# Three small moves on TensorE and VectorE in a recommendation tower: ones products at the start, other banks in the second turn, a later norm

### Which function is being tuned?

```python
h = gelu(_ln(x @ W1.T + b1, g, be)); s = (h @ W2.T + b2).reshape(B, 4, 512)   # twice: sr, si
out_r, out_i = attention(sr, si)
attn_r = out_r @ Wo_r.T + bo_r
attn_i = out_i @ Wo_i.T + bo_i
R = einsum('bnd,ned->bne', attn_r, int_Wr) - einsum('bnd,ned->bne', attn_i, int_Wi)
I = einsum('bnd,ned->bne', attn_r, int_Wi) + einsum('bnd,ned->bne', attn_i, int_Wr)
f = cos(arctan2(I_i*R_j - R_i*I_j, R_i*R_j + I_i*I_j)) * strength
sup_r = einsum('bijd,bjd->bd', f, R); sup_i = einsum('bijd,bjd->bd', f, I)
norm = sqrt(sum(sup_r**2 + sup_i**2) + 1e-08)
mr, mi = measurement products of sup_r / norm, sup_i / norm
y = tower(concat(gelu(_ln(sqrt(mr**2 + mi**2) @ post_W.T + post_b)), x))
```

### What was edited?

TensorE starts with 20 matmuls of a 128 x 128 tile of equal constants with itself, into a bank that is overwritten later. In turn 1 alone, the first part of the output projection goes into banks 4 to 7, and ScalarE reads it from there; its wait becomes one for the last turned copy of the attention output (bank 7), and the wait for `ri_ready` moves to the second part, where the wait for `a_ready` stood. In turn 1 alone, VectorE runs `norm` after `cross` and `parts` of the fourth interaction.

```diff
+WARM = 20
         def tensor(pe):
             pe.wait_ge(consts, 2)
+
+            for k in range(WARM):
+                pe.matmul(mean_bank[:, 0:P], ones[:, :], ones[:, :], start=True, stop=True)
             for ph in PHASES:
...
+        def out_bank(i, part, mt):
+
+            return bank[4 + mt] if (i, part) == (1, 0) else bank[mt]
+
...
-                act.activation(a_t[:, part, mt, :], bank[j % 4][:, :], ACT.Identity,
+                act.activation(a_t[:, part, mt, :], out_bank(i, part, mt)[:, :], ACT.Identity,
                                bias=cols[:, BO_R + part, mt:mt + 1]).then_inc(S["a_ready"], 1)
...
                 if over:
                     superpose(i - 1, 1)
+                if i > 1:
                     norm(i - 1)
                 cross(i, 3)
                 parts(i, 3)
+                if i == 1:
+                    norm(i - 1)
...
-                if e == 0 and part:
+                if (i, part, e) == (1, 0, 0):
+                    pe.wait_ge(S["t_copied"], TURNED * NT)
+                elif (i, part, e) == (1, 1, 0):
+                    pe.wait_ge(S["ri_ready"], N * i)
+                elif e == 0 and part:
                     pe.wait_ge(S["a_ready"], 8 * i + DT)
...
-                            mm = pe.matmul(bank[mt][:, :], w[:, a_, half, mt * P:(mt + 1) * P], o[:, b_, half, :],
+                            mm = pe.matmul(out_bank(i, part, mt)[:, :], w[:, a_, half, mt * P:(mt + 1) * P], o[:, b_, half, :],
```

### Where does the old version spend its time?

One profiled execution on the slowest core, in us unless ns is written; L12 is line 12 of the kernel. 1 busy time (PEld: TensorE's weight loads), 2 busy tenths in 40 slices (PEclk: granted clock), 3 DMA queues, 4 the chain that ended last, 5 costly groups with the idle time before them and its releaser, 6 DMA issues.

```text
span 2891.8 us, 33369 instructions
## 1 busy us (share of the span) xinstructions
PE 2843.7 (98%) x11856; PEld 2192.7 (76%) x11856; DVE 1788.1 (62%) x2619; ACT 1170.4 (40%) x1808; POOL 31.8 (1%) x42
## 2 busy tenths in 40 slices
PE   8999999999999999999999999999999999999988
PEld 7888878888888888887888888888875555666645
DVE  5655653456434564443426777788776878778884
ACT  4434433344323443253335555555543222333332
POOL 0000000000000000000030000000000000000000
PEclk9999999999999999999999999999999999999999
DMA  7962235522344223467882322232257788888897
GB/s 291 381 221 90 102 110 177 170 95 102 117 152 133 92 102 125 151 217 247 287 329 70 117 78 83 100 104 103 102 203 288 274 333 315 318 330 316 317 361 289
DMA packets 186584, 563.37 MB, mean 195 GB/s; under 512 B 13424, under 2 KB 87280, under 8 KB 137072
## 3 DMA queue, kind: packets, MB, share of 16 engines
q1 hardware_dynamic: 117008, 526.79, 50.1%
q10 hardware_dynamic: 68448, 35.14, 4.1%
q0 software_dynamic: 1024, 0.07, 0.0%
HBM read 452.37 MB, written 109.58 MB: 194 GB/s over the span
## 4 chain that ended last, share of the span: by engine, by line
PE 90%; DVE 4%; DMA 3%; ACT 3%; issue 1%; SPq 0%; ACTq 0%; DVEq 0%
PE bank L826 47%; PE bank L1905 11%; PE bank L1836 11%; PE bank L1852 5%; PE bank L1928 5%; PE bank L1865 4%; PE bank L1989 2%; ACT k_st L1120 1%; DMA ring_f<-wf 1%; PE bank L2047 1%; PE bank L1879 1%; DMA w_raw<-w2r 1%; PE bank L787 1%; DVE work L1418 1%; PE bank L1807 1%
## 5 line engine op out<-in xcount | busy, mean ns | idle before, releaser
L643 DVE TENSOR_TENSOR w_lo<-w_raw,w_hi 128x512 fp32r<-128x512 f32 x536 | 363.7, 690 | 691.4 <-ACT w_hi L498 690.3
L498 ACT CAST w_hi<-w_raw 128x512 fp32r<-128x512 f32 x536 | 324.3, 617 | 410.0 <-PE bank L826 167.6
L826 PE MATMUL bank<-h_hi,w_hi 128*128 128x512 f32 x1024 | 402.7, 393 | 4.5 <-DVE w_lo L643 4.2
L826 PE MATMUL bank<-h_lo,w_hi 128*128 128x512 f32 x1024 | 399.6, 390 | 0.0
L826 PE MATMUL bank<-h_hi,w_lo 128*128 128x512 f32 x1024 | 399.5, 390 | 0.0
L826 PE MATMUL bank<-x_hi,w_hi 128*128 128x512 f32 x992 | 386.4, 390 | 1.1 <-DVE w_lo L643 0.9
L826 PE MATMUL bank<-x_hi,w_lo 128*128 128x512 f32 x992 | 385.9, 389 | 0.0
L826 PE MATMUL bank<-x_lo,w_hi 128*128 128x512 f32 x992 | 385.9, 389 | 0.0
L1836 PE MATMUL bank<-s_in,w_qk 128*128 128x512 f32 x1536 | 368.1, 395 | 0.0
L1905 PE MATMUL bank<-ring_f,a_t 128*128 128x512 f32 x768 | 337.0, 592 | 0.3 <-DMA ring_f<-wf 0.3
L1836 PEld LDWEIGHTS bank<-s_in,w_qk 128*128 128x128 f32 x1536 | 285.8, 188 | 58.1
(11 more groups left out here) (209 smaller groups left out, 3371.2 us busy)
## 6 DMA issues: line engine op xcount, KB each, us to landing
ring_f<-wf SPq DMA_DIRECT2D x80, 1024.0 KB, 6.8
ring_r<-wmeas SPq DMA_DIRECT2D x48, 1024.0 KB, 5.4
w_raw<-w1i SPq DMA_DIRECT2D x32, 1024.0 KB, 4.8
w_raw<-w2r SPq DMA_DIRECT2D x32, 1024.0 KB, 5.4
s<-stage ACTq DMA_DIRECT2D x128, 256.0 KB, 4.5
w_raw<-w2i SPq DMA_DIRECT2D x32, 1024.0 KB, 5.8
s_in<-s SPq DMA_DIRECT2D x32, 1024.0 KB, 7.5
o<-o_stage SPq DMA_DIRECT2D x64, 512.0 KB, 3.0
```

Of the source, the lines that this page charges most:

```text
L498: act.copy(w_hi[:, q, :], w_raw[:, slot, q * QC:(q + 1) * QC]).then_inc(wh_ready, 1)
L643: dve.tensor_tensor(w_lo[:, q, :], w_raw[:, slot, q * QC:(q + 1) * QC], w_hi[:, q, :], ALU.subtract).then_inc(wl_ready, 1)
L826: mm = pe.matmul(out, a_, b_, start=(kt == 0 and k == 0), stop=(kt == KT - 1 and k == 2))
```

### How fast was the old version?

| | |
|---|---|
| time, median of 3 runs | 2895.96 us (2894.76 to 2896.77) |
| time of the profiled execution | 2893.59 us |
| span of the profiled execution | 2891.8 us |
| granted TensorE clock, mean | 0.997 |
| PE busy | 2843.7 us, 98% |
| DVE busy | 1788.1 us, 62% |
| ACT busy | 1170.4 us, 40% |
| chain that ended last: PE / DVE / DMA / ACT | 90% / 4% / 3% / 3% |

### What did the forecast say?

TensorE, busy for 98% of the span, was taken to bound the kernel; 1.3 (start) + 2.3 (turn 1) + 1.6 (turn 2) = 5.2 us saved, giving 2890.9 us, range 2888.8 to 2894.3.

### Faster or slower?

The kernel needs nearly the same time, 0.33% less.

| | before | after |
|---|---|---|
| time, median | 2895.51 us (2893.86 to 2898.62, 6 runs) | 2886.42 us (2884.00 to 2888.07, 6 runs) |
| ratio to before, 95% interval | | 0.9967 (0.9957 to 0.9977) |
| profiled execution, time and span | 2893.59 and 2891.8 us | 2886.18 and 2884.4 us |
| PE busy | 2843.7 us, 98% | 2846.4 us, 99% |

By the medians the change made the kernel 9.1 us faster; by the interval of the ratio it is between 6.7 and 12.5 us. The two profiled executions differ by 7.4 us.

A forecast was written before the change was run, and what follows sets the result against it.

The forecast's parts named there:

- three waits of TensorE in turns 1 and 2: Two gaps in turn 1, 1.47 and 0.87 us, go; the 2.53 us wait at turn 2 shrinks by 1.6 us.
- The ones were counted at 1.3 us: Start: a clock already up saves at most 1.6 us; counted as 1.3, since later pieces may hold up the start.
- the ones fit into the idle 7.66 us: Start: twenty ones products, some eight slow, take about 6 us and fit before the first matmul at 7.66 us.
- The forecast's 6 us for the ones: Start: 0.22 us estimated per 128-column product, twice that on the slow clock; twenty, some eight slow, about 6 us.
- the 1.6 that the estimate left: Start: spare time before the first matmul, with the ones estimated at about 6 us in the idle 7.66.
- Turn 1 was counted at 2.3 us: Turn 1: banks 4 to 7 are free, so 1.47 us for the fourth interaction and 0.87 for the evacuation go.
- The norm behind the last interaction: Turn 2: TensorE waits 2.53 us for the subtraction; norm ahead of it holds VectorE, and 1.6 us go.
- The later squares: After the moved norm: squares and next phases start about 1.6 us later, but VectorE and ScalarE have slack.
- most of it lasts since TensorE hardly waits for loads: Between the three places: most of the 5.2 us lasts to the end, as TensorE hardly waits for loads there.

### Why the prediction missed

The forecast was 5.2 us in all, and 9.1 were measured; the time, 2886.42, lies 2.4 us under the lowest of the range. The direction held.

The main cause of the gain is that three waits of TensorE in turns 1 and 2 went or shrank, as forecast: 4.4 us in the traces (2.8 and 1.6), nearly half of what was measured. The kernel with these two edits alone took 2891.07 against 2894.71 us, 3.6 less. The rest came with the ones and with the clock. The ones alone took 2890.52 against 2894.71, 4.2 us less (1.7 to 6.9), of which the warm start was at most 1.4 in any trace. 80 more TensorE instructions also moved a 16 KB load of code out of a stretch in which the program waits for its last weights, worth 0.9 to 1.4 us in the last turn of the three kernels with the 20 ones.

**The ones were counted at 1.3 us, for the start alone: this is the step that failed.** In the changed kernel TensorE is 1.4 us ahead at its first mean product, which looks like the forecast; but in the five kernels with ones, short or wide, it was 1.4, 0.8, 0.8, 0.3 and -0.2 us, so that 1.4 is the best of five draws and its closeness to the forecast is in part luck. The term left out two things.
- The longer code. With 80 more instructions a load of code that had stood 20.6 us before the end stood 34.7 before it. In four kernels with it at 20.6 two loads of weights around it land 3.9 to 4.1 us apart, in the three with the 20 ones, where it came 34 to 35 us before the end, they land 2.50 apart; the last turn, from its first measurement product to the end, takes 41.2 to 41.4 us in the first group and 39.9 to 40.4 in the second. Five wide products of ones, the same work with a quarter of the instructions, left the code load in its place, and with them the whole change was 6.6 us faster instead of 9.1. With 160 waits in place of the ones the load came 30.5 us before the end, where the loads fill 92%; it held up another load there, TensorE waited 0.62 us for it, and from there to the end the run gained 0.2 us. The Trainium skill says in "Runtime: NRT & Kernel Launch" (Instruction fetch mechanics) that an engine refills its code in blocks of 16 KiB by a DMA queue of its own, and that this is mostly hidden. The packets of 16 KB agree; hidden it was where the loads fill 37%, while among the last loads it cost them 1.4 to 1.6 us (3.94 to 4.07 against 2.50).
- The start of the profiled execution was one draw. Without the ones, 8 products ran at 0.43 us each in the profiled kernel before, 7 with the two turns alone, and 14 with 160 waits ahead of them. At 0.2 us lost for each (0.43 less 0.23) this is 1.6, 1.4 and 2.8 us. The Trainium skill states in "TensorE: Matmul & The Clock Gate" (Part 1) that the number of slow products at the start changes from run to run of the same kernel; the 8 and 7 of two kernels with the same start agree. The wide ones, which warm the clock and leave the code load in its place, brought 2.4 us in the median, with an interval from 0.9 slower to 4.3 faster.

**That the ones fit into the idle 7.66 us** held in the changed kernel (they end at 7.6) but not everywhere: with the ones alone they ended late, and the first real product came at 8.47. The forecast's 6 us for the ones left out that they begin only at 1.04 us, and they took 6.6 to 7.7. So the spare time was a few hundredths of a microsecond, not the 1.6 that the estimate left.

**Turn 1 was counted at 2.3 us and brought 2.8**: right in its mechanism, short by 0.5. The idle times of 1.47 and 0.87 us are counted from the modelled end of the last product; products without a wait overlap by 0.16 us (start to start 0.23 at a length of 0.39), and the first one after a wait costs some 0.08 more (0.31 from start to start), so each wait was worth 0.24 more than its idle time.

**The norm behind the last interaction was counted at 1.6 us and brought 1.6**: the wait at turn 2 fell from 2.53 to 0.92 us. The later squares cost nothing, as forecast: TensorE shows no wait in turn 2 behind its start. With norm put back, and the rest of the change kept, the wait was 2.54 again.

**That most of it lasts since TensorE hardly waits for loads** was too simple. It does wait for loads, in the last turn. In the profiled execution after, a late landing near 400 us took 1.7 us back; the clock after the wait near 1320 us then gave 1.6 (granted 0.89 there against 0.77 before) and near 2790 us 0.45 (0.89 against 0.77). All of these differ from kernel to kernel by no rule that the parts of the change explain, and in two single traces they hide or feign gains of the size of its parts.

The 7.4 us between the two profiled executions are thus 1.4 at the start, 1.7 lost near 400 us, 1.6 and 0.45 from the clock, 2.8 and 1.6 in turns 1 and 2, 1.1 in the last turn and some 0.1 between these places. The 9.1 us of the medians hold more of the clock. All six executions of the changed kernel had a mean granted clock of 0.998, and of 65 later executions of the kernel before 26 had that, with medians of 2893.9 to 2894.2 us on three chips: at the same clock the change is worth 7.5 to 7.8 us. By this comparison some 1.5 of the 9.1 goes with the clock.

What stays open: whether the changed kernel had the higher clock by luck, or because the shift of the whole program in time makes the slow stretches shorter as a rule; and how the 4.2 us of the ones alone divide between the start, the code load and the clock in the median, since in the one trace 3.2 of its 4.9 came from the clock near 1320 us.

### What carries over to other kernels?

Added instructions are not only work: they can move the later loads of code of that engine (here 80 moved the last one by 14 us, 20 left it). In a kernel that ends on a saturated stream of weights, look where the loads of code fall before and after a change, and prefer few wide instructions or many short ones by that. A gap taken out of a full engine is worth its idle time plus the lost overlap of the instructions around it (here 2.8 us for 2.3 of idle time). For parts of one to two microseconds, compare the starts of the same instruction along the two traces, and do it with more than one trace: the difference of two executions mixes the change with the draw of the clock and of single landings. Where every execution has its granted clock on record, compare executions of the same clock.

### What did the runs show of the hardware that was not expected?

- One load of 16 KB of instructions between loads of 1 MB set the landing of two of them 3.94 to 4.07 us apart in place of 2.50, although its packet took only 1.07 us on one of 16 engines. Moved by 10 us, it set two other loads 4.03 us apart in place of 2.75.
- The granted clock near 1320 us, after a wait of 2.8 to 3.5 us, was 0.77, 0.89 or 1.00 over the same 15 us in eight kernels whose code there is the same.
- The granted clock is shown as 1.00 from the start of the span, while the first 8 products of the kernel before ran at 0.43 us each and those behind them at 0.23. At the start the pace of the rows tells the clock, not the column.
- 160 waits for a signal that had long come held TensorE until 9.77 us, although the splits that its first product needs were ready by 7.5 us in that run.
